# A six-stage decoder: activations read and written in place, and causal attention with two banks each for scores, projections and transposed probabilities

**Profiler page.** One profiled execution on the slowest core, in us unless ns is written; L12 is line 12 of the kernel. 1 busy time (PEld: TensorE's weight loads), 2 busy tenths in 40 slices (PEclk: granted clock), 3 DMA queues, 4 the chain that ended last, 5 costly groups with the idle time before them and its releaser, 6 DMA issues. The chain is left out here.

```text
span 2390.4 us, 35301 instructions
## 1 busy us (share of the span) xinstructions
PE 1805.8 (76%) x11227; PEld 1105.4 (46%) x11330; DVE 1623.6 (68%) x2494; ACT 1151.8 (48%) x1855; POOL 972.6 (41%) x783
## 2 busy tenths in 40 slices
PE   6888888888477776576677877776776888488887
PEld 4666666666245554465232323232324556333332
DVE  2555555554699983455689898999895877355555
ACT  2555455554387864000655655565543656132332
POOL 1222222222276674001366566656664655032323
PEclk9999999999577876587899888899997989599999
DMA  3000000000101000011000000000001110000000
GB/s 114 10 15 18 18 13 13 13 14 14 35 19 37 25 27 32 18 66 62 9 5 18 18 9 9 18 18 9 4 14 52 53 41 36 18 9 26 26 13 26
DMA packets 42216, 59.38 MB, mean 25 GB/s; under 512 B 6600, under 2 KB 19349, under 8 KB 42005
## 3 DMA queue, kind: packets, MB, share of 16 engines
q1 hardware_dynamic: 42132, 58.32, 6.9%
HBM read 14.26 MB, written 2.10 MB: 7 GB/s over the span
## 5 line engine op out<-in xcount | busy, mean ns | idle before, releaser
L1646 POOL TENSOR_TENSOR m_read<-m_state,m_c_wide 128x512 f32<-128x512 f32 x256 | 363.0, 1418 | 237.1 <-DVE m_state L1898 225.5
L1898 DVE TENSOR_TENSOR_SCAN m_state<-m_decay,psum 128x512 f32<-128x512 f32 x256 | 312.3, 1220 | 12.0
L246 POOL TENSOR_TENSOR probs<-probs,row_inv 128x512 f32<-128x512 f32 x128 | 130.5, 1041 | 444.1 <-DVE row_inv L455 444.1
L1703 PE MATMUL psum<-m_read,w_ident 128*128 128x512 f32 x512 | 290.1, 654 | 23.8 <-POOL m_read L1646 17.3
L444 DVE TENSOR_REDUCE row_max<-psum 128x4 f32<-128x512 f32 x128 | 87.8, 686 | 258.3 <-PE psum L293 258.3
L823 PE MATMUL psum<-w_ident,s_probs 128*77 128x128 f32 x1024 | 178.0, 320 | 43.4 <-POOL s_probs L702 31.5
L1891 DVE TENSOR_TENSOR psum<-psum,m_du 128x512 f32<-128x512 f32 x256 | 175.1, 684 | 40.1 <-PE psum L1692 38.4
L702 POOL TENSOR_TENSOR s_probs<-s_probs,s_row_inv 128x1232 f32<-128x1232 f32 x64 | 143.9, 2249 | 140.7 <-DVE s_row_inv L1051 140.5
L946 ACT ACTIVATE s_probsT<-psum 77x512 f32<-77x512 f32 x256 | 144.5, 589 | 102.5 <-PE psum L823 102.0
L823 PEld LDWEIGHTS psum<-w_ident,s_probs 128*77 128x77 f32 x1024 | 135.6, 173 | 97.2 <-issue 40.9
L1692 PE MATMUL psum<-m_parts,part_rows 128*128 128x512 bf16 x247 | 102.2, 419 | 100.8 <-DVE m_state L1898 100.0
(11 more groups left out here) (247 smaller groups left out, 4222.1 us busy)
## 6 DMA issues: line engine op xcount, KB each, us to landing
x_all<-ys SPq DMA_DIRECT2D x40, 256.0 KB, 2.3
xT_all<-yTs SPq DMA_DIRECT2D x40, 256.0 KB, 2.3
xs<-x_all SPq DMA_DIRECT2D x40, 256.0 KB, 2.3
xTs<-xT_all SPq DMA_DIRECT2D x32, 256.0 KB, 2.3
ctxTs<-in_ctxT SPq DMA_DIRECT2D x16, 154.0 KB, 2.5
xTs<-in_xT SPq DMA_DIRECT2D x8, 256.0 KB, 2.7
xs<-in_x SPq DMA_DIRECT2D x8, 256.0 KB, 2.8
s_xT<-xT_all SPq DMA_DIRECT2D x8, 256.0 KB, 3.4
```

Source lines behind the costliest of these rows:

```text
L246: pool.tensor_tensor(probs[:, q % 4, :, :], probs[:, q % 4, :, :], row_inv[:, q % 4, :].unsqueeze(2).broadcast_to([P, 4, P]), ALU.mult).th ...
L1646: pool.tensor_tensor(read[:, m % RR, :], state[:, m % R, :], c_wide[:, n % RC, :], ALU.mult).then_inc(read_done, 1)
L1703: pe.matmul(sum_bank[t][:, :], c.w["ident"][:, :], read[:, m % RR, :], start=False, stop=(n == NS - 1)).then_inc(summed, 1)
L1898: dve.tensor_tensor_scan(state[:, m % R, :], decay[:, m % RD, :], drive_bank[m % 2][:, :], 0.0, ALU.mult, ALU.add).then_inc(scanned, 1)
```

**Timings so far.**

| what | value |
| --- | --- |
| profiled execution | 2392.17 us, its span 2390.4 us |
| busy share of the span | TensorE (PE) 76%, VectorE (DVE) 68%, ScalarE (ACT) 48%, GpSimd (POOL) 41% |
| mean granted TensorE clock | 0.886 of full speed |
| 300 to 360 us (causal attention) | PE busy 52.82 us, DVE 32.68, ACT 30.23, POOL 15.29; clock 1.00 |
| 360 to 420 us (causal attention) | PE busy 53.61 us, DVE 32.40, ACT 30.55, POOL 15.28; clock 1.00 |
| load `xTs<-xT_all`, 32 of 256 KB | median 2.3 us from issue to landing |
| store `xT_all<-yTs`, 40 of 256 KB | median 2.3 us from issue to landing |

**Computes.**

```python
x = _layernorm(x + _L0_attn_ref(x, w_q, w_k, w_v, w_o))     # causal attention, 16 heads of 64
x = _layernorm(x + _L0_xattn_ref(x, ctx, ctx, ...))         # cross attention, 77 keys, learned temperature
x = _layernorm(x + _L0_ffn_ref(x, router_w, expert_weights))  # 8 linear experts, top 2
x = _layernorm(x + _L1_attn_ref(x, ...))                    # mamba: a scan over 128 tokens
x = _layernorm(x + _L1_xattn_ref(ctx, ctx, x, mask, ...))   # cross attention, 77 keys, mask
x = _layernorm(x + _L1_ffn_ref(x, ...))                     # 8 gated experts, top 2, and a shared one
...
def _L0_attn_ref(x, w_q, w_k, w_v, w_o):
    q = jnp.einsum('bsd,hqd->bhsq', x, w_q)
    ...
    masked = jnp.where(causal, -jnp.inf, scores)
    weights = jax.nn.softmax(masked / jnp.sqrt(jnp.float32(dq)), axis=-1)
    out = jnp.einsum('bhst,bhtv->bhsv', weights, v)
    cat = out.transpose(0, 2, 1, 3).reshape(b, s, -1)
    return jnp.einsum('bsf,df->bsd', cat, w_o)
```

**Change tried.** The loads of `xs` and `xTs` and the store of `yTs` remain in the first stage's inputs only (loads from memory outside the core). Every later stage reads its group directly from `x_all` and `xT_all`, at an address that a register holds, and ScalarE writes the transposed result straight into `xT_all`. The last cross attention still copies its queries by DMA, into two tiles with a semaphore each. In the causal stage the projections and the transposed probabilities get two banks each, and the scores have two instead of four.

```diff
+def rows_of(c, g):
+    return c.xs[:, :, :] if c.n0 == 0 else c.x_all[:, bass.ds(g * G, G), :]
+def columns_of(c, g):
+    return c.xT_all[:, bass.ds(g * W, W)]
...
     act.wait_ge(c.y_transposed, n + 2)
-    act.wait_ge(c.yT_stored, (n + 1) * 16)
-    act.activation(c.yTs[:, :], bank[:, :], ACT.Copy).then_inc(c.yT_copied, 1)
+    act.activation(columns_of(c, n - c.n0), bank[:, :], ACT.Copy).then_inc(c.yT_copied, 1)
...
-    if target_T is not None:
-        sp.wait_ge(c.yT_copied, n + 2)
-        sp.dma_start(target_T[:, bass.ds(g * W, W)], c.yTs[:, :]).then_inc(c.yT_stored, 16)
...
     sp.wait_ge(c.y_stored, (c.n0 + NG) * 16 + 16)
-    if not c.last:
-        sp.wait_ge(c.yT_stored, (c.n0 + NG) * 16 + 16)
...
-    load_xT(c, sp, n0, 0, source_T)
-    load_xs(c, sp, n0, 0, source)
     if first:
+        load_x(c, sp, 0)
         load_late(c, sp)
     with sp.Fori(0, NG - 1) as g:
-        load_xT(c, sp, g + n0 + 1, g + 1, source_T)
-        load_xs(c, sp, g + n0 + 1, g + 1, source)
-        store_x(c, sp, g + n0, g, target, target_T)
+        if first:
+            load_x(c, sp, g + 1)
+        store_x(c, sp, g)
...
-    proj_bank = bank(0)
-    score_bank = [bank(1), bank(2), bank(3), bank(4)]
-    probsT_bank, outT_bank = bank(5), bank(6)
+    proj_bank, score_bank, probsT_bank = [bank(0), bank(1)], [bank(2), bank(3)], [bank(4), bank(5)]
+    outT_bank = bank(6)
...
-                pe.wait_ge(scores_shifted, g * (2 * S) + (2 * s + 1))
-                out = [score_bank[2 * (s % 2)], score_bank[2 * (s % 2) + 1]]
+                pe.wait_ge(scores_shifted, g * (2 * S) + (2 * s + 3))
...
-                    last = pe.transpose(probsT_bank[:, m * P:(m + 1) * P], probs[:, q % 4, m, :],
+                    last = pe.transpose(probsT_bank[half][:, m * P:(m + 1) * P], probs[:, q % 4, m, :],
...
-            ones_credit(act, [(proj_copied, 1), (probsT_copied, 1), (outT_copied, 1)])
+            ones_credit(act, [(proj_copied, 2), (probsT_copied, 2), (outT_copied, 1)])
...
             def scale(g, e):
                 dve.wait_ge(w_done, g * E + (e + 1))
                 dve.wait_ge(used, g * E + (e + 1))
-                if e == 0:
-                    dve.wait_ge(c.xTs_loaded, (g + n0 + 1) * 16)
-                dve.tensor_tensor(scaled[:, e % R, :], w_bank[e % 2][:, :], c.xTs[:, :], ALU.mult)\
+                dve.tensor_tensor(scaled[:, e % R, :], w_bank[e % 2][:, :], columns_of(c, g), ALU.mult)\
```

More of the change, by code:

```diff
@@ L48, in ones_credit @@
         engine.sem_inc(semaphore, count)
+def rows_of(c, g):
+    return c.xs[:, :, :] if c.n0 == 0 else c.x_all[:, bass.ds(g * G, G), :]
+def columns_of(c, g):
+    return c.xT_all[:, bass.ds(g * W, W)]
 def tail_dve_variance(c, dve, n):
-    dve.wait_ge(c.xs_loaded, (n + 1) * 16)
-    dve.tensor_tensor(c.resid[:, :, :], c.y_bank[:, :].rearrange("p (j d) -> p j d", j=G), c.xs[:, :, :],
+    if c.n0 == 0:
+        dve.wait_ge(c.xs_loaded, (n + 1) * 16)
+    dve.tensor_tensor(c.resid[:, :, :], c.y_bank[:, :].rearrange("p (j d) -> p j d", j=G), rows_of(c, n - c.n0),
                       ALU.add).then_inc(c.resid_done, 1)
@@ L103, in tail_act, with load_x, store_x @@
     act.wait_ge(c.y_transposed, n + 2)
-    act.wait_ge(c.yT_stored, (n + 1) * 16)
-    act.activation(c.yTs[:, :], bank[:, :], ACT.Copy).then_inc(c.yT_copied, 1)
[L108 to L123, removed]
-    sp.dma_start(target[:, bass.ds(g * G, G), :], c.ys[:, :, :]).then_inc(c.y_stored, 16)
-    if target_T is not None:
-        sp.wait_ge(c.yT_copied, n + 2)
-        sp.dma_start(target_T[:, bass.ds(g * W, W)], c.yTs[:, :]).then_inc(c.yT_stored, 16)
[L130 to L134, removed]
+    act.activation(columns_of(c, n - c.n0), bank[:, :], ACT.Copy).then_inc(c.yT_copied, 1)
+def load_x(c, sp, g):
+    sp.wait_ge(c.xTs_used, g + 1)
+    sp.dma_start(c.xTs[:, :], c.xT_dram[:, bass.ds(g * W, W)]).then_inc(c.xTs_loaded, 16)
+    sp.wait_ge(c.resid_done, g + 1)
+    sp.dma_start(c.xs[:, :, :], c.x_dram[:, bass.ds(g * G, G), :]).then_inc(c.xs_loaded, 16)
+def store_x(c, sp, g):
+    target = c.out_dram if c.last else c.x_all
+    sp.wait_ge(c.y_normed, g + c.n0 + 1)
+    sp.dma_start(target[:, bass.ds(g * G, G), :], c.ys[:, :, :]).then_inc(c.y_stored, 16)
 def all_stored(c, sp):
     sp.wait_ge(c.y_stored, (c.n0 + NG) * 16 + 16)
-    if not c.last:
-        sp.wait_ge(c.yT_stored, (c.n0 + NG) * 16 + 16)
 def load_late(c, sp):
@@ L165, in sp_stage @@
         sp.wait_ge(c.late_loaded, 16 * len(c.late))
[L168 to L182, removed]
 def causal_attention(c, nc, stage):
@@ L271, in project @@
                         hp = 4 * (ch % 2) + m
-                        last = pe.matmul(proj_bank[:, m * P:(m + 1) * P], w[:, hp * P:(hp + 1) * P], xj,
+                        last = pe.matmul(proj_bank[ch % 2][:, m * P:(m + 1) * P], w[:, hp * P:(hp + 1) * P], xj,
                                          start=True, stop=True)
                 else:
-                    last = pe.matmul(proj_bank[:, :], xj, c.w["a_wv"][:, (ch - 4) * 512:(ch - 3) * 512],
+                    last = pe.matmul(proj_bank[ch % 2][:, :], xj, c.w["a_wv"][:, (ch - 4) * 512:(ch - 3) * 512],
                                      start=True, stop=True)
@@ L282, in scores @@
                 if s % 2 == 0:
-                    pe.wait_ge(proj_copied, g * (G * CH) + (s // 2 * CH + 4 + 1))
-                pe.wait_ge(scores_shifted, g * (2 * S) + (2 * s + 1))
-                out = [score_bank[2 * (s % 2)], score_bank[2 * (s % 2) + 1]]
+                    pe.wait_ge(proj_copied, g * (G * CH) + (s // 2 * CH + 4 + 2))
+                pe.wait_ge(scores_shifted, g * (2 * S) + (2 * s + 3))
                 for half in range(2):
-                    mask = pe.matmul(out[half][:, :], c.ident16[:, :], c.causal16[:, :], start=True, stop=False)
+                    mask = pe.matmul(score_bank[half][:, :], c.ident16[:, :], c.causal16[:, :], start=True, stop=False)
                 if s == 2 * (G - 1):
@@ L292, in scores @@
                         rows, hp = slice(64 * half, 64 * half + 64), 4 * (s % 2) + m
-                        last = pe.matmul(out[half][:, m * P:(m + 1) * P], qT[rows, r, hp, :], kT[rows, r, hp, :],
+                        last = pe.matmul(score_bank[half][:, m * P:(m + 1) * P], qT[rows, r, hp, :], kT[rows, r, hp, :],
                                          start=False, stop=(m == 3))
@@ L309, in times_v @@
                 j = s // 2
-                pe.wait_ge(probsT_copied, g * (2 * S) + (2 * s + 3))
+                pe.wait_ge(probsT_copied, g * (2 * S) + (2 * s + 4))
                 if s % 2 == 0:
-                    pe.wait_ge(proj_copied, g * (G * CH) + (j * CH + CH + 1))
+                    pe.wait_ge(proj_copied, g * (G * CH) + (j * CH + CH + 2))
                 pe.wait_ge(outT_copied, g * S + (s + 1))
@@ L350, in steps @@
                     if s == TAIL and former:
-                        pe.wait_ge(probsT_copied, g * (2 * S) + 2 * (s - 1) + 2 if before else g * (2 * S) + 1)
-                        tail_pe(c, pe, g - 1 + n0, probsT_bank)
+                        pe.wait_ge(probsT_copied, g * (2 * S) + 2 * (s - 1) + 2 if before else g * (2 * S) + 2)
+                        tail_pe(c, pe, g - 1 + n0, probsT_bank[1])
                     if before:
@@ L394, in copy_probsT @@
                 act.wait_ge(pv_done, g * S + (s + 3))
-                act.activation(probsT[:, half, :, :], probsT_bank[:, :].rearrange("p (m t) -> p m t", m=4),
+                act.activation(probsT[:, half, :, :], probsT_bank[half][:, :].rearrange("p (m t) -> p m t", m=4),
                                ACT.Copy).then_inc(probsT_copied, 1)
@@ L442, in shift @@
                 dve.wait_ge(transposed, g * (2 * S) + (q + 1))
-                src = score_bank[q % 4][:, :].rearrange("p (m t) -> p m t", m=4)
+                src = score_bank[half][:, :].rearrange("p (m t) -> p m t", m=4)
                 dve.tensor_reduce(row_max[:, half, :], src, X, ALU.max)
@@ L549, in cross_attention @@
         v_bias = sb(pre + "v_bias", [P, P])
+        queries_loaded = [sem(pre + f"queries_loaded{i}") for i in range(2)]
         mask_loaded, w_qk_done, w_qk_copied = sem(pre + "mask_loaded"), sem(pre + "w_qk_done"), sem(pre + "w_qk_copied")
@@ L568, in cross_attention, with __init__ @@
     class Body:
-        def __init__(self, k, g, base):
-            self.k, self.g, self.base, self.order = k, g, base, entries_of(k)
+        def __init__(self, k, g, base, half):
+            self.k, self.g, self.base, self.half, self.order = k, g, base, half, entries_of(k)
             self.former = entries_of(k - 1)
@@ L601, in run @@
         for k in range(3):
-            body(Body(k, k, base))
+            body(Body(k, k, base, k // 2))
             base += len(entries_of(k))
@@ L606, in run @@
             for i in range(2):
-                body(Body(3 + i, r * 2 + (3 + i), base + r * (2 * step) + i * step))
```

(70 more changed lines are left out.)

19 lines of the change are left out of this document (7 added, 12 removed).

**Effect.** The edit saved 4.7% of the run time.

The changed kernel takes 2278.19 us (four runs, 2271.09 to 2282.8) against 2390.24 us of the kernel before in the same comparison: 0.9529 of it, 95% interval 0.9498 to 0.956.

What follows compares the result with a forecast made beforehand. Outside three changing places the kernel was taken as bound by VectorE or TensorE as before. Gains of 28 (causal stage), 13 (linear experts) and 14 us (stage ends and expert starts) sum to 55, giving 2335 us, between 2313 and 2360.

Steps and rivals of the forecast that it cites:

- elsewhere the kernel is bound by VectorE or TensorE as before: Whole kernel outside three changing places (causal stage, linear experts, stage ends and expert starts): limits stay, no gain counted.
- the causal steps, 28 us: Causal stage: two banks shorten a pair of steps by 0.6 and 0.4 us, 32 pairs, about 30, put at 28.
- which wait is left: Causal stage: ScalarE's order (exponential, copy, copy) still sets the products with v; no separate size given.
- which banks matter: Causal stage: projection chunks and transposes wait for ScalarE's copies; two banks let TensorE run ahead, within the 28 us.
- the halved score banks cost nothing: Causal stage: shifts end some 3 us before the next scores start, so two score banks should cost nothing.
- The rival of a kernel 1.3 us slower per step: Causal stage: shifts enter TensorE's loop, 64 steps lose 83 us against 27 saved, about 2445 us; chance of slower 0.03.
- the linear experts, 13 us: Linear experts: the unhidden load of xTs at each group's start goes, 1.9 us seven times, 13 us.
- the stage ends, 14 us: Five stage ends lose the wait for the transposed store, 9 us; expert stage starts lose loads of xTs, 5 us.
- addresses from registers cost nothing: VectorE and TensorE: addresses from registers may cost a little; nothing was taken off the forecast for them.

**Why the prediction was wrong in size and right in direction.**

The change made the kernel 112 us faster, 2278.19 us against 2390.24. Two independent causes share it. The second projection bank in the causal stage is worth 53 to 55 us: with the new banks alone the kernel took 2341.27 us against 2394.26. Reading and writing the activations in place is worth 60 us: with that alone it took 2333.98 us. The forecast had 55 us for everything: 28 for the causal stage, 13 for the linear experts, 14 between stages. Set against the two traces, which lie 115.6 us apart, it missed 25 us in the last cross attention, 20 in the causal steps, 9 in the first projections and 9 in the linear experts.

- **A step that failed: "elsewhere the kernel is bound by VectorE or TensorE as before".** It left out the last cross attention, which gained 25 us. There the load of the next queries stood in the sync engine's queue behind the store of the transposed rows, which waited 10.7 us for a copy; the queries landed too late and VectorE stood idle 3.9 to 5.6 us at each of five group starts, 23.5 us in all. The change deletes that store, and the load moves up. With only the order of the queue changed, and every transfer kept, the kernel before fell to 2367.51 us against 2394.26; with the wait put back into the changed kernel it rose from 2278 to 2299.92. VectorE was busy 159 of 203 us there and TensorE 167, which looks like a limit until one asks what ended their pauses; the forecast gives no row for this stage.
- **A term mis-sized: the causal steps, 28 us.** They gave 48. A step is half the heads of one sequence; an even step holds two chunks of projections, an odd one four. The even steps shrank by 0.60 us (7.97 to 7.37), as forecast; the odd ones by 0.92 (9.37 to 8.45), where 0.4 was forecast, 29 us in all for 13. An odd step has three hand-overs between its chunks; in the trace of one, two of them made TensorE wait 0.38 and 0.25 us, and the forecast's 0.4 is about the first alone. Which of them it counted, and where the rest of the 0.92 lay, stays open. The first six chunks, which no step contains, gave another 9 us; the forecast left them out.
- **Right: which wait is left.** The forecast said that ScalarE's order would go on setting the products with v. Their wait grew from 25.5 to 52.1 us; moving one copy forward in ScalarE's order, together with the layer norm's transpose behind the product with v, took 34 us more off and brought that wait to 26.9.
- **Half right: which banks matter.** The forecast counted waits of projections and of transposes. Two projection banks alone (with two for scores) gave 2339.89 us against 2394.86; two banks for the transposed probabilities alone (with two for scores) gave 2392.02, 3 us. Beside two projection banks they gave nothing either (2341.27 us with them, 2339.89 without). The traces show the wait moving and not ending: with them alone TensorE's wait before the second transposes (10.1 us) went, and its wait before the q projections rose from 14.0 to 23.9; beside two projection banks the wait before the products with v rose from 33.7 to 52.2. The Trainium skill, in "Perfetto Trace Analysis", section "Matmuls", advises letting independent groups of products rotate through banks so that copying one out overlaps the next. The runs agree for the projections, at 55 us; for the transposed probabilities they show almost nothing. That the copy itself stood there behind other work of ScalarE fits the 34 us of the copy moved forward; that run moved a second thing too, so the share of each is not shown.
- **Right: the halved score banks cost nothing.** With two instead of four and nothing else the kernel took 2394.33 us against 2394.86 (ratio 0.9994 to 1.0016). The rival of a kernel 1.3 us slower per step did not come.
- **A term mis-sized: the linear experts, 13 us.** They gave 22 (17 to 24 over the traces of other runs with the same code in this stage). The wait itself is as forecast, 4.75 us down to 2.75, seven times, 14 us. The rest goes with TensorE's clock: the mean granted clock of the stage rose from 0.81 to 0.91 of full speed, between the levels of 1.2 and 2.4 GHz, once its pause at each group's start got shorter. With that pause filled with products that nobody reads, and the wait left as long as it was, the kernel got 10.5 us faster (2380.74 against 2391.26) and the clock of the stage rose to 0.95. The Trainium skill, in "TensorE: Matmul & The Clock Gate", section "HAM oscillation — how this bites in real kernels", describes waits for DMA between bursts of products that throttle TensorE again; the traces agree, with 0.81 where the pause stood and 0.95 where it was filled.
- **Right: the stage ends, 14 us.** The forecast took the wait for the last store out of five stage ends and a load out of the start of both expert stages. The five gaps between stages, with the first cross attention's body, gave 15.7, and the two before the expert stages most, 5.5 and 4.2; this is read from the two traces, and no run isolates it.
- **Right as far as can be seen: addresses from registers cost nothing.** The forecast took nothing off for them. The scan of the mamba stage took 2.6 us longer and the gated experts 2.0, but the traces of all runs spread as much: the scan takes 623.4 to 626.1 us in eight traces with the old addresses and 623.2 to 626.0 in five with registers, the gated experts to the end 307.8 to 312.9 and 310.5 to 313.6. A cost of a few us in all isn't excluded; a run that changes only the addressing was not made.

Another order of ScalarE's copies, and weights of the next experts' group spread before the last products of the one at hand, give a kernel of 2221.84 us, faster than the kernel before and the changed one (0.9291 of the kernel before, 0.9274 to 0.9308).

**What to carry to other kernels.**

When a store leaves a queue, look at what stood behind it: here about 25 of the 60 us of reading and writing in place came from a load that no longer waited its turn, and moving one line bought as much without the rest (2367.51 us against 2394.26). For a bank that is copied out, ask first whether the producer waits for the bank or the copier is late for its own reasons. In this kernel a second bank gave 55 us in the first case and 3 in the second, where moving the copy forward gave 34 (with the layer norm's transpose moved too). Where the granted clock of a stretch is below one, ask of a pause of TensorE also what the products behind it lose: in the linear experts the wait for the load cost 14 us itself, and the slower products behind it 3 to 10 more.

**What the runs showed of the hardware that was not expected.**

Products that nobody reads can pay for themselves by more than was thought: 64 of them in the linear experts made that stage 10.8 us shorter (120.3 to 109.5) where 4 to 8 were expected, with its granted clock up from 0.81 to 0.95.

At the start of the kernel the granted clock and the durations disagree. Windows of the first projections, in the kernel before and in the changed one:

```profile
15.20:30.90 15.70, 12.27 (x37) 8.29 (x38) 0.00 (x0) 2.98 (x5) 0.00 (x0) 1.00 0.79 231
```

```profile
15.40:22.30 6.90, 6.90 (x37) 5.67 (x38) 0.00 (x0) 2.98 (x5) 0.00 (x0) 1.00 0.90 243
```

Both show a granted clock of 1.00 (the number before the DMA share), yet the same 37 recorded products keep TensorE busy 12.27 us in one and 6.90 in the other: 5.4 of the 9 us gained there are shorter products, the rest pauses. A chunk of eight takes 2.07 us all the way where TensorE pauses 0.69 us between chunks, and 1.06 later in the same kernel. The durations say half speed; the record of the clock does not, and no run here tells why.
